# A seven-stage graph network kernel: node places counted by one-hot products, own rows gathered in the first stage, own parts summed in PSUM

## The chip, the cores and the metric

One core of a Trainium2 chip runs the whole program. The metric is the device time of one execution in microseconds (us). Three runs of the kernel before took 5054.97, 5052.55 and 5055.29 us; the median is 5054.97 us.

## The reference, cut to what matters

There are 50000 nodes and 50000 edges, and every row has D = 96 numbers in float32. The edges are sorted by their destination `dst`; `src` is random. Four layers follow each other, each inside `x = layernorm(x + layer(x))`:

```
L0:  h = relu(segsum((x@W1)[src]*w, dst) + x@W1_loop + b1)
     h = relu(segsum((h@W2)[src]*w, dst) + h@W2_loop + b2);   layer = (x+h)/2
L1:  q, k, v, e from x and edge_attr; s = exp(clip(sum(k[src]*q[dst]*e)/sqrt(12)))
     layer = segsum(v[src]*s, dst) / (segsum(s, dst) + 1e-6)
L2:  layer = relu((x + segsum(x[src], dst))@W1 + b1)@W2 + b2
L3:  mean_agg(y) = segsum(y[src], dst)/deg;  layer = (mean_agg(x) + mean_agg(mean_agg(x)))/2
```

Every segment sum needs rows of other nodes: `table[src]`, one gathered row for each edge.

## The kernel before, in words

The list of edges is padded to 50176 = 98 x 512. Work goes in 98 groups of 512 edges or nodes, each laid out as 128 partitions by T = 4 rows. A node that is the destination of some edge is kept at the place of its last edge in the sorted list (the first half of the tables `h_t`, `x1_t`, ...), any other node at its own number (the second half). To know where a source node's row lies, the kernel must turn a node's number into that place.

First comes a preparation. SP loads `src`, `dst` and the weights of the edges, DVE works out flags, first and last slots of each segment and degrees for all edges at once (128 x 392), SP stores them as `meta_t`, `flags_f` and `flags_b`, and it stores a default place for all 50176 nodes into the first two words of each row of `node_t` (L441, 50176 pieces of 8 bytes). SP then loads 18 weights and biases (L468, L470). After that come seven stages, A to G, with a barrier between each two (`finish` and `s_phase`):

- A: for each group of nodes, the part of L0 that needs no neighbour (x@W1_loop, a second product, a layernorm into `x1_t`). GpSimd (POOL) scatters the places, four indirect DMAs of 128 x 8 bytes for each group (L728). SP stores x and the own part x@W1_loop side by side into `node_t`.
- B: for each group of edges POOL gathers source rows with their places (`src_rows`, four indirect DMAs) and the own rows of the destinations with their own part (`wide_rows`, four more). PE turns the weighted source rows (`turn`), DVE does the segmented sum as a scan along the list (L1476), PE multiplies by W1, DVE adds the own part (L1542), ACT applies relu. Beside this B does the own part of the second product of L0, and the whole of layer 2 for nodes that are nobody's destination, with two layernorms.
- C: the second product of L0 on the gathered `h_t`, and the edge features. D: attention. E: layer 2. F and G: the two means of layer 3. C to F gather four times a group, G gathers four times and scatters four times.

Each engine has its own program, written out by hand. `ticks` calls a body once a tick; `at(k)` gives the step of the group that is k ticks old, so the order in the body is the order in which the engine takes steps of groups of different ages. Each step waits for semaphores of other engines (`wait_ge`). Tiles fed by DMA have four slots (DEPTH = 4), other tiles two, and PSUM banks one or two. SP issues the ordinary loads and stores in order, and its `free` waits until a slot's last reader is done. `times` is 4 products, recorded as 8 PE instructions at L344; `times_cols` is one product of 512 columns, recorded as 2 at L350; `turn` is 4 transposes (L332). `ln_newton` are small DVE steps of 128x4, and `ln_apply_act` (L416) are four ACT steps.

Of the kernel before, what the change touches and what calls it, by code (L numbers as in the profile page):

```python
# [16 lines left out]
I32 = mybir.dt.int32  # L17
BF16 = mybir.dt.bfloat16
ALU = mybir.AluOpType
# [11 lines left out]
SRC, DST, WEIGHT, END_DST, START_DST, SLOT, FIRST, INV_DEG, IS_END, HALF_INV = range(10)  # L31
NF = 10
# [6 lines left out]
    "A": dict(x_turned=1, x_cols=1, loop1_done=1, own_part=1, h_rows=1, h_turned=1, h_cols=1, loop2_done=1,  # L39
              half=1, y1=1, ln1_stats=2, ln1_dve=4, ln1_act=2),  # L40
    "B": dict(weighted=1, ids_made=2, scanned=1, src_turned=1, conv_done=1, summed=1, conv_out=1, h_turned=1,
              h_cols=1, loop2_done=1, own_part=1, x2_turned=1, x2_cols=1, mlp1_done=1, mlp_hidden=1,
              mlp2_done=1, y2=1, ln2_stats=2, ln2_dve=4, ln2_act=3, ln1_stats=2, ln1_dve=4, ln1_act=3),
    "C": dict(weighted=1, end_kept=1, scanned=1, src_turned=1, edge_turned=1, edge_cols=1, e_done=1, e_cols=1,
              conv_done=1, summed=1, half=1, y1=1, ln1_stats=2, ln1_dve=5, ln1_act=3),
# [9 lines left out]
    "A": dict(meta_in=1, x_in=1, scattered=4, node_stored=1, h_stored=1, x1_stored=1),  # L55
    "B": dict(meta_in=1, flags_in=1, x_in=1, src_in=4, own_in=4, own_out=1, conv_stored=1, own_part_stored=1,
              x2_stored=1, x3_stored=1, ids_stored=1),
    "C": dict(source_in=1, meta_in=1, flags_in=1, x_in=2, edge_in=1, src_in=4, e_stored=1, x1_stored=1),
# [3 lines left out]
    "G": dict(source_in=1, meta_in=1, index_in=1, x_in=2, src_in=4, scattered=4),  # L62
# [48 lines left out]
def ticks(eng, groups, delay, body):  # L111
# [5 lines left out]
    def tick(n, u, j):  # L117
# [7 lines left out]
        body(at)  # L125

    for n in range(DEPTH * warm):
        tick(n, n % DEPTH, n // DEPTH)
    rounds = (groups - 1) // DEPTH
    assert rounds > warm  # L130
    with eng.Fori(warm, rounds) as j:
        for u in range(DEPTH):
            tick(DEPTH * j + u, u, j)
    for n in range(DEPTH * rounds, groups + delay):
        tick(n, n % DEPTH, n // DEPTH)


def gnn_kernel(nc, a, out):
# [7 lines left out]
    ROW = 2 * (2 + D)  # L146
    X_PART, OWN_PART = slice(2, 2 + D), slice(2 + D, 2 + 2 * D)
# [5 lines left out]
    CH = EP // CHUNKS  # L153
    assert N == E and 0 < NLAST <= GR and NLAST % T == 0 and D < P
# [14 lines left out]
    node_sources = node_t.rearrange("n (h w) -> (n h) w", h=2)  # L169
# [17 lines left out]
    with ExitStack() as ctx:  # L187
# [110 lines left out]
        def f32(tile):  # L298
            return tile.bitcast(F32)
# [1491 lines left out]
```

## Time and profile before

| what | value |
|---|---|
| median of three runs | 5054.97 us |
| the profiled execution | 5047.52 us |
| its span, first to last instruction | 5045.9 us |
| mean granted clock of TensorE | 0.668 of 2.4 GHz |
| busy: PE, DVE, ACT, POOL | 58%, 61%, 46%, 72% |
| POOL instructions that are indirect DMAs | 3528 (9 x 392) |
| preparation, from 0 to the first scatter | 131 us |
| A, B, C, D | 131 to 645, 647 to 1709, 1712 to 2276, 2278 to 2938 us |
| E, F, G | 2940 to 3470, 3472 to 3996, 4000 to 5046 us |

The profile gives one execution. A busy share says how long an engine worked, not whether it set the pace; a stage's pace is its length over 98 groups. POOL issues all indirect DMAs, so its rows give the price of one: the issue on the engine and a pause before it. The granted clock is given in parts of 2.4 GHz, so 0.50 stands for 1.2 GHz.

### The profile page before, as it was taken

Reading aid. Unit: us, or ns where it says so; the run is one execution under the profiler, and the core shown is the slowest. Engines: PE = TensorE matmul, PEld = TensorE weight load, DVE = VectorE, ACT = ScalarE, POOL = GpSimd, SP = SyncE. Lnnn points to the kernel's source line nnn. Section 1 sums busy time; section 2 is a strip of 40 time slices with the busy share of each in tenths; the row PEclk is TensorE's granted clock in tenths of the full one; section 3 lists DMA queues with packets and bytes.
Section 4 is the critical chain, followed back from the end, with each engine's and each line's share of the span. In section 5 each row is a group of like instructions: output and inputs, shape, how many; then the busy total and the mean of one; then the engine's idle time right before and its main releaser. Section 6 shows DMA issues by size and latency. Waiting matters only on the chain.

```text
span 5045.9 us, 93168 instructions
## 1 busy us (share of the span) xinstructions
PE 2944.5 (58%) x13532; PEld 2169.4 (43%) x13532; DVE 3064.4 (61%) x12803; ACT 2334.1 (46%) x6469; POOL 3648.8 (72%) x3549
## 2 busy tenths in 40 slices
PE   0778758888888677777888867774333211111111
PEld 0778746666666555553444445553222211111111
DVE  2566645555555588888999967775555444444443
ACT  0555535555555566664666644544555411111111
POOL 1777777777777577767777657776777677777777
PEclk9776756656566677778999977776555555555555
DMA  9777756666666688885555535555666633333332
GB/s 40 177 198 194 199 150 182 182 182 181 182 181 181 166 233 237 238 222 131 142 141 140 142 97 131 135 133 129 175 175 175 146 83 82 82 81 80 78 75 55
DMA packets 1041662, 748.29 MB, mean 148 GB/s; under 512 B 607016, under 2 KB 976282, under 8 KB 1041454
## 3 DMA queue, kind: packets, MB, share of 16 engines
q1 hardware_dynamic: 880078, 523.05, 41.0%
q0 software_dynamic: 119168, 166.62, 16.5%
q10 hardware_dynamic: 42336, 57.82, 3.2%
q14 instruction: 62, 0.51, 0.0%
q8 instruction: 18, 0.29, 0.0%
HBM read 442.39 MB, written 313.23 MB: 150 GB/s over the span
## 4 chain that ended last, share of the span: by engine, by line
POOL 34%; issue 34%; DVE 9%; DMA 8%; PE 7%; SPq 2%; ACT 2%; POOLq 2%; DVEq 1%; ACTq 0%
POOL deep_rows L722 11%; POOL src_rows L722 8%; POOL wide_rows L722 7%; POOL out_dram L728 5%; POOL node_t L728 3%; DMA deep_rows<-x_t,srcs 3%; PE bank L344 2%; PE bank L332 2%; PE bank L350 2%; DVE ln_st L358 2%; SPq L468 1%; DMA srcs<-source 1%; DVE deep_cols L1476 1%; DMA node_t<-meta 1%; DVE cols L1476 1%
## 5 line engine op out<-in xcount | busy, mean ns | idle before, releaser
L722 POOL DMA_INDIRECT deep_rows<-x_t,srcs x1176 | 1242.3, 1056 | 488.1 <-issue 345.6
L332 PE MATMUL bank<-ident,deep_rows 128*96 128x128 f32 x3136 | 643.7, 354 | 1314.1 <-DMA deep_rows<-mean_t,srcs 858.3
L416 ACT ACTIVATE rows<-rows,ln_s 128x96 f32<-128x96 f32 x1960 | 753.7, 455 | 1040.3 <-DVE ln_s L401 1029.1
L332 PEld LDWEIGHTS bank<-ident,deep_rows 128*96 128x96 f32 x3136 | 469.7, 166 | 1400.8 <-DMA deep_rows<-mean_t,srcs 673.6
L1476 DVE TENSOR_TENSOR_SCAN cols<-flag,cols,bank 96x512 f32<-96x512 bf16 x485 | 616.3, 1271 | 723.9 <-PE bank L332 678.1
L344 PE MATMUL bank<-L_gnn_W,cols 96*128 96x96 f32 (+1 forms) x3136 | 609.6, 366 | 204.6 <-DVE cols L1476 128.9
L344 PEld LDWEIGHTS bank<-L_gnn_W,cols 96*128 96x128 f32 (+1 forms) x3136 | 560.3, 272 | 352.5 <-ACT cols L1272 141.6
L728 POOL DMA_INDIRECT node_t<-meta x392 | 388.9, 992 | 236.3 <-DMA meta<-meta_t 123.9
L722 POOL DMA_INDIRECT deep_rows<-h_t,srcs x392 | 419.8, 1071 | 153.6 <-issue 110.7
L722 POOL DMA_INDIRECT deep_rows<-mean_t,srcs x392 | 399.8, 1020 | 135.7 <-issue 119.8
L332 PE MATMUL bank<-ident,rows 128*96 128x128 f32 x1568 | 366.2, 379 | 224.7 <-ACT rows L1165 119.0
L722 POOL DMA_INDIRECT src_rows<-node_t,meta x392 | 393.5, 1004 | 129.9 <-issue 118.9
L722 POOL DMA_INDIRECT wide_rows<-node_t,meta x392 | 400.8, 1022 | 119.5 <-issue 119.5
L728 POOL DMA_INDIRECT out_dram<-rows,meta x392 | 390.8, 997 | 125.1 <-issue 118.8
L332 PEld LDWEIGHTS bank<-ident,rows 128*96 128x96 f32 x1568 | 254.1, 178 | 473.4 <-DVE rows L1464 202.4
L344 PE MATMUL bank<-L_gnn_W_loop,cols 97*128 97x96 f32 x2352 | 449.4, 357 | 2.9 <-ACT cols L1126 2.1
L344 PEld LDWEIGHTS bank<-L_gnn_W_loop,cols 97*128 97x128 f32 x2352 | 439.6, 278 | 5.9 <-ACT cols L1126 2.6
L358 DVE BATCH_NORM_STATS2 ln_st<-rows 128x6 f32<-128x96 f32 x2352 | 431.8, 250 | 7.0
L1464 DVE TENSOR_TENSOR rows<-src_rows,meta 128x384 f32<-128x384 f32 x98 | 54.9, 561 | 512.1 <-issue 275.9
L416 ACT ACTIVATE deep_rows<-deep_rows,ln_s 128x96 f32<-128x96 f32 x392 | 151.1, 456 | 440.4 <-DVE ln_s L401 435.0
L370 DVE BATCH_NORM_AGGREGATE ln_mv<-ln_st 128x2 f32<-128x6 f32 x3136 | 295.1, 159 | 77.9 <-DVE ln_st L358 72.3
L377 ACT ACTIVATE ln_s<-ln_mv,eps_col 128x4 f32<-128x4 f32 x784 | 227.4, 290 | 246.5 <-DVE ln_mv L370 233.5
(158 smaller groups left out, 5161.8 us busy)
## 6 DMA issues: line engine op xcount, KB each, us to landing
deep_rows<-x_t SPq DMA_DIRECT2D x490, 192.0 KB
x_t<-rows SPq DMA_DIRECT2D x294, 192.0 KB
node_t<-wide_rows SPq DMA_DIRECT2D x98, 388.0 KB
h_t<-rows SPq DMA_DIRECT2D x196, 192.0 KB, 2.6
x_t<-rows ACTq DMA_DIRECT2D x196, 192.0 KB
flag<-flags_b SPq DMA_DIRECT2D x294, 96.0 KB
flag<-flags_f SPq DMA_DIRECT2D x196, 96.0 KB
x_own<-wide_rows SPq DMA_DIRECT2D x98, 192.0 KB
```

Source lines behind the costliest of these rows:

```text
L332: last = pe.transpose(order(psum[bank][0:D, :])[:, :, t], rows[:, t, :], ident[:, :])
L344: last = pe.matmul(rows_of(bank)[:, t, :], lanes(cols)[:, :, t], weight, start=(i == 0), stop=(i == len(products) - 1))
L350: return pe.matmul(psum[bank][0:weight.shape[1], :], weight, cols, start=True, stop=True)
L358: last = dve.bn_stats(ln_tiles[n - 1][0][:, st.s2, t, :], y[:, t, :])
L370: last = dve.bn_aggr(mv[:, st.s2, t, :], stats[:, st.s2, t, :])
L377: act.activation(sc[:, st.s2, 1, :], mv[:, st.s2, :, 1], ACT.Ln, bias=eps_col[:, 0:1]).then_inc(ac.sem, 1)
L416: last = act.activation(result[:, t, :], y[:, t, :], ACT.Identity, bias=sc[:, st.s2, 6, t:t + 1], scale=sc[:, st.s2, 5, t:t + 1])
L468: sp.dma_start(tile[0:D, 0:D], a[n]).then_inc(s_weights, 16)
L722: pool.indirect_dma_start(out=tile, out_offset=None, in_=table, in_offset=bass.IndirectOffsetOnAxis(ap=index, axis=0), bounds_check=table. ...
L728: pool.indirect_dma_start(out=table, out_offset=bass.IndirectOffsetOnAxis(ap=index, axis=0), in_=tile, in_offset=None, bounds_check=scale ...
L1464: dve.tensor_tensor(result[:, st.s2], rows, weight, ALU.mult).then_inc(s["weighted"].sem, 1)
L1476: dve.tensor_tensor_scan(order(result[0:rows, slot(st), :]), order(flag[0:rows, st.s, :]), order(data), initial=initial, op0=ALU.mult, op1 ...
```

## The change: what it does

- The table of default places and the scatters are gone. In the first 56 ticks of A, DVE makes for 7 x 128 edges of each tick two one-hot tiles in bf16, of the low 8 bits and of the high bits of `dst` (14 instructions of 128x256 and 128x196), and PE multiplies them into one PSUM bank (14 products), which ends as a 98 x 512 histogram of `dst`. After DVE's tick 56 `find_places` scans it once, adds what lies before each row of it (one product on PE), and makes the places, in some 20 DVE instructions of 98x512. ACT stores them into `node_t` with one DMA of 50176 pieces of 8 bytes.
- In A, POOL gathers the own rows x[dst] from the input (four a group, 384 bytes a row), SP stores them as `x_own`. SP copies x into `node_t` from DRAM to DRAM. The other work of A starts eight ticks later (LAG). Its layernorm is applied on ACT, not on DVE, and it also keeps the variance of each row for B.
- In B the four gathers of `wide_rows` are gone. SP loads `x_own`, PE turns it, ACT copies it to SBUF, and PE adds its product with W1_loop to that with W1 in the same bank, so DVE's addition goes. The first layernorm of B becomes a multiplication by a factor that is worked out once for all rows. The own part of L0's second product goes from B to C.
- In C, SP loads the rows of `h_t` in the place of `own_part`, PE turns them, ACT copies them, and PE sums both products in the bank; DVE's addition goes.
- A meta row has 7 words, not 10. D to G are otherwise as they were.

```diff
+    ROW = 2 + D
+    X_PART = slice(2, 2 + D)
+    SPLIT = C // HOT // DEPTH
...
-            sp.wait_ge(s_pool_const, 6)
-            sp.dma_start(node_t[:, 0:2].rearrange("(p c) f -> p c f", p=P), f32(node_row)[:, :, :])\
-                .then_inc(s_tables_out, 16)
...
+            sp.dma_start(node_t[N:EP, X_PART], a["x"][0:EP - N, :]).then_inc(s_tables_out, 16)
...
-                    free((sg["scattered"], st.back(DEPTH)))
+                    free((sg["src_in"], st.back(DEPTH)))
...
+                        sp.dma_start(node_t[0:(NG - 1) * GR, X_PART].rearrange("(g n) d -> g n d", n=GR)[st.g],
+                                     nodes_in.rearrange("(g n) d -> g n d", n=GR)[st.g])\
+                            .then_inc(sg["copied"].sems[st.s], 16)
+                if st := at(3):
+                    save(st, sg["own_out"], sg["src_in"], flat(own[:, st.s]), x_own)
+                if st := at(LAG):
...
+                if st := at(LAG + 3):
...
+                if st := at(LAG + 6):
...
-                    scatter(pool, node_places, meta[:, st.s, t, END_DST:END_DST + 1],
-                            f32(meta[:, st.s, t, SLOT:SLOT + 2]), sg["scattered"], st, ROW // 2)
+                    gather(pool, own[:, st.s, t, :], a["x"], meta[:, st.s, t, DST:DST + 1], sg["src_in"], st)
...
-                if old:
+                if old := st.back(DEPTH):
                     pool.wait_ge(*sb_["weighted"].of(old))
                     pool.wait_ge(*sb_["ids_made"].of(old))
                 settle(pool)
                 for t in range(T):
-                    gather(pool, src_rows[:, st.s, t, :], node_sources, meta[:, st.s, t, SRC:SRC + 1],
-                           sb_["src_in"], st)
-                if old:
-                    pool.wait_ge(*sb_["summed"].of(old))
-                    pool.wait_ge(*sb_["own_out"].of(old))
-                    settle(pool)
-                for t in range(T):
-                    gather(pool, wide_rows[:, st.s, t, :], node_t, meta[:, st.s, t, DST:DST + 1],
-                           sb_["own_in"], st)
+                    gather(pool, src_rows[:, st.s, t, :], node_t, meta[:, st.s, t, SRC:SRC + 1], sb_["src_in"], st)
...
+            def count(st):
+                pe.wait_ge(s_hot, st.g + 1)
+                for i in range(HOT):
+                    first = isinstance(st.g, int) and st.g == 0 and i == 0
+                    last = isinstance(st.g, int) and st.g == C // HOT - 1 and i == HOT - 1
+                    for half in range(2):
+                        done = pe.matmul(psum[1][0:NG, half * LO:(half + 1) * LO], hot_hi[:, st.s2, i, half, :],
+                                         hot_lo[:, st.s2, i, :], start=first and half == 0,
+                                         stop=last and half == 1)
+                done.then_inc(s_hot_in, 1)
...
+                    pe.wait_ge(*sb_["own_cols"].of(st))
+                    if old := st.back(1):
+                        pe.wait_ge(*sb_["conv_out"].of(old))
+                    times(pe, 3, (seg[0:D, st.s2], w["L0_gnn_W1"][:, :]),
+                          (xo_c[:, st.s2], w["L0_gnn_W1_loop"][:, :])).then_inc(sb_["conv_done"].sem, 1)
...
+                    pe.wait_ge(*sb_["own_in"].of(st))
+                    if old := st.back(1):
+                        pe.wait_ge(*sb_["own_cols"].of(old))
+                    turn(pe, 5, xo[:, st.s]).then_inc(sb_["own_turned"].sem, 1)
...
+                    pe.wait_ge(*sc["own_cols"].of(st))
+                    if old := st.back(2):
+                        pe.wait_ge(*sc["half"].of(old))
+                    times(pe, 6 + st.s2, (seg[0:D, st.s2], w["L0_gnn_W2"][:, :]),
+                          (h_c[:, st.s2], w["L0_gnn_W2_loop"][:, :])).then_inc(sc["conv_done"].sem, 1)
...
+                    pe.wait_ge(*sc["own_in"].of(st))
+                    if old := st.back(1):
+                        pe.wait_ge(*sc["own_cols"].of(old))
+                    turn(pe, 1, ho[:, st.s]).then_inc(sc["own_turned"].sem, 1)
...
+            def store_places():
+                act.wait_ge(s_places, PLACES_ALL)
+                act.dma_start(node_t[:, 0:2].rearrange("(p c) f -> p c f", p=NG), f32(places)).then_inc(s_places_out, 16)
+            ticks(act, NG, 4, phase_a, SPLIT + 1, store_places)
...
+            def one_hots(st):
+                if old := st.back(2):
+                    dve.wait_ge(s_hot_in, old.g + 1)
+                for i in range(HOT):
+                    c = bass.ds(st.g * HOT + i, 1)
+                    dve.tensor_scalar(hot_lo[:, st.s2, i, :], iota_lo[:, :], lo[:, c], None, ALU.is_equal)
+                    last = dve.tensor_scalar(hot_hi[:, st.s2, i, :, :], iota_hi[:, :, :], hi[:, c], None,
+                                             ALU.is_equal)
+                last.then_inc(s_hot, 1)
...
+                    dve.wait_ge(*d.of(st, 3))
+                    dve.scalar_tensor_tensor(t1, v, 1.0, r, ALU.mult, ALU.mult).then_inc(d.sem, 1)
+                    dve.wait_ge(*d.of(st, 4))
+                    dve.scalar_tensor_tensor(spread[:, bass.ds(st.g, 1), :].rearrange("p g t -> p (g t)"), t1, 1.0, r,
+                                             ALU.mult, ALU.mult).then_inc(d.sem, 1)
+                    ln_newton(dve, sg, 1, st, 3)
...
+                made_by(dve.tensor_copy(hist, psum[1][0:NG, :]))
+                dve.tensor_scalar(taken, hist, 0.0, None, ALU.is_gt)
+                dve.tensor_reduce(hist_sum, hist, AX.X, ALU.add).then_inc(s_places, 1)
+                made[0] += 1
+                dve.memset(rank_sum[:, :], 1.0)
+                ones_row = ones[0:NG, 0:1].to_broadcast([NG, GR])
+                made_by(dve.tensor_tensor_scan(upto, ones_row, hist, initial=0.0, op0=ALU.mult, op1=ALU.add))
+                dve.wait_ge(s_before, 1)
+                made_by(dve.tensor_scalar(end_no.bitcast(I32), upto, psum[5][0:NG, 0:1], -1.0, ALU.add, ALU.add))
+                made_by(dve.scalar_tensor_tensor(first_no.bitcast(I32), end_no.bitcast(I32), 1.0, hist, ALU.add,
+                                                 ALU.subtract))
+                place(end_no)
+                place(first_no)
+                choose(0, end_no)
+                choose(1, first_no)
+                assert made[0] == PLACES_ALL
+            ticks(dve, NG, 4, phase_a, SPLIT, find_places)
...
+                    dve.tensor_tensor(x2[:, st.s], x1[:, st.s],
+                                      spread_r[1][:, bass.ds(st.g, 1), :].rearrange("p g t -> p (g t)").unsqueeze(2)
+                                      .to_broadcast([P, T, D]), ALU.mult).then_inc(sb_["x2_made"].sem, 1)
...
-                if st := at(2):
-                    dve.wait_ge(*sb_["own_in"].of(st))
-                    dve.wait_ge(*sb_["conv_done"].of(st))
-                    if old := st.back(2):
-                        dve.wait_ge(*sb_["conv_out"].of(old))
-                    dve.tensor_tensor(hsum[:, st.s2], rows_of(3), wide_rows[:, st.s, :, OWN_PART], ALU.add)\
-                        .then_inc(sb_["summed"].sem, 1)
```

## Rows read from the trace of the kernel before

**Rows 1.** Windows: length; busy PE, PEld, DVE, ACT, POOL; clock; DMA share; GB/s.
```profile
131.00:645.00 514.00, 401.87 (x2352) 386.95 (x2352) 309.14 (x1568) 278.67 (x686) 388.89 (x392) 0.72 0.75 192
647.00:1709.00 1062.00, 843.09 (x3724) 682.44 (x3724) 539.69 (x2940) 592.22 (x1666) 794.29 (x784) 0.61 0.65 176
1712.00:2276.00 564.00, 417.11 (x1764) 285.37 (x1764) 448.83 (x1764) 334.64 (x882) 419.79 (x392) 0.71 0.85 227
2278.00:2938.00 660.00, 543.48 (x2352) 268.26 (x2352) 636.03 (x1960) 397.27 (x980) 455.43 (x392) 0.97 0.52 135
```

**Rows 2.** Groups of instructions, POOL's indirect DMAs in stages A, B and C.
```profile
L728 POOL DMA_INDIRECT node_t<-meta x310 | 307.6, 992 | 94.6 <-issue 88.5 <-DMA meta<-meta_t 6.1
...
L722 POOL DMA_INDIRECT wide_rows<-node_t,meta x304 | 310.4, 1021 | 92.6 <-issue 92.6
...
L722 POOL DMA_INDIRECT deep_rows<-h_t,srcs x364 | 391.0, 1074 | 111.0 <-issue 102.4 <-DMA srcs<-source 7.3 <-DVE rows L1464 1.2
```

**Rows 3.** Timeline of the preparation: start, duration, engine, line.
```profile
35.89 0.68 SPq L441 DMA_DIRECT2D node_t<-node_row  x1
...
43.24 71.06 SPq L468 DMA_DIRECT2D L_gnn_W<-in_L_gnn_W_dram  x2
...
64.88 0.53 DVE L1409 COPY meta_all<-halo 128x392 int32<-128x392 int32 x1 [10.04 <-issue]
...
88.25 0.52 DVE L1455 TENSOR_SCALAR meta_all<-meta_all 128x392 f32<-128x392 f32 x1
...
120.35 0.37 SPq L473 DMA_DIRECT2D meta_t<-meta_all  x1
...
131.05 1.16 POOL L728 DMA_INDIRECT node_t<-meta  x1 [116.93 <-DMA meta<-meta_t]
```

**Rows 4.** DMA issues: size and time from issue to landing.
```profile
node_t<-node_row SPq DMA_DIRECT2D x1, 392.0 KB, 83.3
```

**Rows 5.** Groups of DVE's instructions in stage A (200 to 600 us).
```profile
L408 DVE TENSOR_SCALAR rows<-rows,ln_mv,ln_s 128x96 f32<-128x96 f32 x308 | 82.8, 347 | 11.6 <-DVE ln_s L395 10.4 <-issue 0.2
...
L392 DVE SCALAR_TENSOR_TENSOR ln_s<-ln_s 128x4 f32<-128x4 f32 x77 | 12.8, 166 | 2.7
```

**Rows 6.** Timeline of the preparation: two DVE instructions with one scalar per partition.
```profile
81.65 0.42 DVE L1448 TENSOR_SCALAR work<-work,small 128x392 f32<-128x392 f32 x1
81.99 0.42 DVE L1449 TENSOR_SCALAR work<-work,small 128x392 f32<-128x392 f32 x1
```

**Rows 7.** Timeline of PE in stage A, granted clock 1.00 there.
```profile
629.60 1.03 PE L344 MATMUL bank<-L_gnn_W_loop,cols 97*128 97x96 f32 x8
630.46 0.60 PE L332 MATMUL bank<-ident,rows 128*96 128x128 f32 x4
630.90 1.03 PE L344 MATMUL bank<-L_gnn_W_loop,cols 97*128 97x96 f32 x8
```

**Rows 8.** Timeline of PE in stage D, granted clock near 1.00.
```profile
2599.43 1.02 PE L350 MATMUL bank<-heads,head_sum 96*104 96x512 f32 x2
2600.29 1.02 PE L350 MATMUL bank<-deep_cols,L_gnn_Wv 97*104 97x512 f32 x2
2602.18 1.10 PE L350 MATMUL bank<-deep_cols,L_gnn_Wk 97*96 97x512 f32 x2 [0.87 <-DVE heads L1630]
```

**Rows 9.** Timeline of PE in stage B, granted clock 0.50 there.
```profile
1000.53 3.56 PE L344 MATMUL bank<-L_gnn_W,cols 97*128 97x96 f32 x16
1003.89 1.91 PE L350 MATMUL bank<-cols,L_gnn_W 97*96 97x512 f32 x2
1005.60 1.06 PE L332 MATMUL bank<-ident,rows 128*96 128x128 f32 x4
1006.45 1.06 PE L332 MATMUL bank<-ident,deep_rows 128*96 128x128 f32 x4
```

**Rows 10.** Groups of ACT's instructions in stage B (800 to 1600 us).
```profile
L416 ACT ACTIVATE deep_rows<-deep_rows,ln_s 128x96 f32<-128x96 f32 x304 | 117.2, 456 | 332.2 <-DVE ln_s L401 326.7 <-DVE ln_s L395 5.5
...
L1148 ACT ACTIVATE cols<-bank 96x512 f32<-96x512 f32 x76 | 44.3, 582 | 0.0
```

**Rows 11.** What reads or writes `node_t`: duration in ns, minimum, median, maximum.
```profile
L728 POOL DMA_INDIRECT node_t<-meta x392: 975/977/1338, 131.1 to 638.3; - x196
```

More of the change, by code:

```diff
@@ L108, in of, with ticks, tick @@
         return self.sems[st.s], self.bases[st.s] + 16 * self.per * (st.h + 1)
-def ticks(eng, groups, delay, body):
+def ticks(eng, groups, delay, body, split=None, then=None):
     warm = -(-(delay + DEPTH) // DEPTH)
-    def tick(n, u, j):
+    def tick(n, u, j, early):
         def at(k):
@@ L123, in at, with loop @@
             return Step(g, s, j + (u - k - s) // DEPTH, groups)
-        body(at)
+        if split is None:
+            body(at)
+        else:
+            body(at, early)
+    def loop(first, end, early):
+        with eng.Fori(first, end) as j:
+            for u in range(DEPTH):
+                tick(DEPTH * j + u, u, j, early)
     for n in range(DEPTH * warm):
-        tick(n, n % DEPTH, n // DEPTH)
+        tick(n, n % DEPTH, n // DEPTH, True)
     rounds = (groups - 1) // DEPTH
     assert rounds > warm
-    with eng.Fori(warm, rounds) as j:
-        for u in range(DEPTH):
-            tick(DEPTH * j + u, u, j)
+    if split is None:
+        loop(warm, rounds, False)
+    else:
+        loop(warm, split - 1, True)
+        for n in range(DEPTH * (split - 1), DEPTH * split):
+            tick(n, n % DEPTH, n // DEPTH, True)
+        then()
+        loop(split, rounds, False)
     for n in range(DEPTH * rounds, groups + delay):
-        tick(n, n % DEPTH, n // DEPTH)
+        tick(n, n % DEPTH, n // DEPTH, False)
 def gnn_kernel(nc, a, out):
@@ L196, in gnn_kernel @@
         deep_rows = [sb(f"deep_rows{i}", [P, DEPTH, T, D]) for i in range(4)]
-        wide_rows = sb("wide_rows", [P, DEPTH, T, ROW])
-        src_rows = sb("src_rows", [P, DEPTH, T, 2 + D])
+        src_rows = sb("src_rows", [P, DEPTH, T, ROW])
+        hot_lo = sb("hot_lo", [P, 2, HOT, LO], BF16)
+        hot_hi = sb("hot_hi", [P, 2, HOT, 2, NG], BF16)
+        iota_lo = sb("iota_lo", [P, LO], BF16)
+        iota_hi = sb("iota_hi", [P, 2, NG], BF16)
+        later = sb("later", [NG, NG])
+        spread = sb("spread", [P, NG, T])
+        spread_r = [sb(f"spread_r{i}", [P, NG, T]) for i in range(2)]
         end_mask = sb("end_mask", [P, DEPTH, T])
@@ L299, in f32 @@
             return tile.bitcast(F32)
+        hi, lo = rank_tmp[:, 0:C], rank_tmp[:, C:2 * C]
+        (hist, upto), (end_no, first_no) = ([tile[0:NG, i, :] for i in range(2)] for tile in head_tiles[:2])
+        places = head_tiles[2][0:NG].rearrange("p i c -> p (i c)").rearrange("p (c f) -> p c f", f=2).bitcast(I32)
+        hist_sum = small[0:NG, 8:9]
+        node_no = rank_neg[0:NG, 0:GR].bitcast(I32)
         def word(st, f):
@@ L518, in _ @@
             sg = signals("A")
-            nodes = wide_rows
+            own, nodes = deep_rows[:2]
             half, h, y1, x1 = row_tiles[:4]
@@ new lines, in phase_a @@
+                if st := at(3):
+                    save(st, sg["own_out"], sg["src_in"], flat(own[:, st.s]), x_own)
+                if st := at(LAG):
+                    old = st.back(DEPTH)
+                    free((sg["x_turned"], old), (sg["y1"], old))
+                    if isinstance(st.g, int) and st.g == NG - 1:
+                        sp.dma_start(flat(nodes[0:NLAST // T, st.s]),
+                                     a["x"][(NG - 1) * GR:N, :].rearrange("(p t) d -> p (t d)", t=T))\
+                            .then_inc(sg["x_in"].sems[st.s], 16)
+                    else:
+                        load_rows(st, sg["x_in"], nodes, nodes_in, st.g)
@@ L1444, in _ @@
             step(dve.memset(small[:, 6:7], 0.0))
+            assert done[0] == PREP_CARRY
             dve.wait_ge(s_prep_pe, 5)
```

427 lines of the change are left out of this document (220 added, 207 removed).

## The prediction

> **What bounds the kernel now.** I read the table of stages first, then the windows [rows 1], then POOL's groups [rows 2]. A takes 514/98 = 5.24 us a group, B 1062/98 = 10.84, C 5.76, D 6.73. One indirect DMA costs POOL its own time plus a pause of some 0.305 us: 992 + 305 ns in A, four of them 5.19 us; 1021 + 305 in B, eight 10.6; 1074 + 305 in C, four 5.5. So A, B and C run at POOL's pace, and the reader is to see that the sum of four or eight issues nearly fills the stage's tick. D does not (DVE is busy 636 of 660 us). The preparation has another bound: at 35.89 us SP issues the 50176 pieces of 8 bytes, which take 83.3 us to land [rows 4]; SP's weight loads behind them stand 71.06 us, DVE once waits 10.04 us for nothing that the profile names, and the first scatter starts at 131.05 though DVE's last instruction was at 88.25 [rows 3].
>
> **The change part by part.** All sums are made in the profiled execution (5047.52 us, span 5045.9), and it lies 7.5 us below the median of the three runs.
>
> Preparation. Without the 50176 pieces SP is free at once: 18 loads, some 7 us. DVE works from about 45 us. Its block from L1409 to L1455 took 23.9 us [rows 3]; 11 instructions of 0.4 to 0.9 us leave it and 4 of about 0.4 come in, net -4.6. It ends near 66 us. From SP's L473 to POOL's first took 10.7 us [rows 3]. A starts near 78 us, 53 earlier. Bounds: 0 gained if something else held SP, 60 at most.
>
> A, the dense work's DVE. Before, DVE was busy 309/98 = 3.15 us a group [rows 1]. L408 goes (82.8/77 = 1.07), three steps of 0.166 come [rows 5]: 2.6 us. The one-hots are not in the trace. Their bounds: a 128x4 step costs 0.166, and the nearest form, a TENSOR_SCALAR of 392 float32 with a scalar per partition, starts 0.34 us after its like [rows 6]. 14 times this is 2.3 to 4.8 us. The widths are 196 and 256 in bf16, between the two, so I take 0.24 each: 3.4. A counting tick costs DVE 6.0 us, more than POOL's 4 x (1.02 + 0.305) = 5.3 to 5.4.
>
> A, PE. At the full clock eight L344 instructions take 0.86 us and four transposes 0.44 [rows 7]; at 1.2 GHz 1.68 (half of 3.36) and 0.85 [rows 9]. The dense part of A is 16 and 8: 2.6 or 5.1 us. A product of 256 bf16 columns is not in the trace either; between a transpose of 128 columns (0.11; cold 0.21) and one L350 instruction of 512 (0.43; cold 0.86) [rows 7 to 9], I take 0.11 warm, 0.21 cold, the lower end, since one pass of 256 columns is nearest to a transpose's one pass of 128; 14 are 1.5 or 3.0. Together 4.1 us warm, under DVE, but 8.1 cold, over it. Before, A ran at a mean clock of 0.72 [rows 1], so some ticks are cold. I take 6.6 us a tick for the 56 ticks, from 5.4 to 8.5.
>
> A, order. SP stays at most three groups ahead of the landed gathers (its store of own rows), and loads x for a group eight ticks later; so the dense work starts after six groups, 32 us. Also SP's tick n waits for dense tick n-10, so a slow DVE holds SP, and through the missing meta loads POOL. Then: 32 + 56 x 6.6 + 12 for `find_places` (20 instructions at about 0.6) = 414 us until dense tick 56 is done. POOL then has about 32 groups left, 171 us. When it ends, 11 SP ticks of dense work remain, at ACT's pace: 2.84 - 0.5 + 4 x 0.386 = 3.9 [rows 1, 10], with waits 4.2, makes 46. Before, this tail was 8 us. Sum 631. ACT's DMA of 50176 pieces starts near dense tick 60. Alone it took 83 us; the 200 us left of A have about a quarter of the DMA engines free (share 0.75 [rows 1]), 50 us, so it is not hidden wholly: I take +20 (0 to 70). A: 651 us against 516 from start to start, B starts at 729 instead of 647: +82 in all.
>
> B. POOL's four gathers fall away: 10.84 goes to 5.3. Late next is PE, whose work is the same as before: 24 L344 instructions, 2 of L350 and 12 transposes. Warm that is 3 x 0.86 + 0.86 [rows 8] + 3 x 0.44 = 4.8 us, cold 3 x 1.68 + 1.71 + 3 x 0.85 = 9.3 [rows 9]. There is a wait in each tick: PE turns x2, then the own rows, last in a tick, and begins the next with the product that needs their copy. ACT has two copies of 0.58 [rows 10] to make from the first of these turns on, 1.31 us with the hops, PE covers 0.44: 0.87 us idle. A cycle is 5.7 warm, 10.2 cold. The nearest rows for the clock are D's: PE busy by much, with one gap of 0.87 us in 6.5, at 0.97 [rows 1, 8], whereas B before had long gaps after fast stretches. I take 6.2 us, nearest to warm. DVE was busy 540/98 = 5.5 [rows 1]; the first layernorm's 12 instructions and the addition take 2.2 away, the new multiplication brings 0.6: 3.9. ACT was busy 6.0 and loses the own part's copies, 4 x 0.386 and two roots, net 2.5: 3.5. SP has eight DMAs in place of nine. All three are hidden under 5.7. B: 98 x 6.2 + 17 for filling = 625 against 1065: -440. Bounds 5.4 to 10.2 a group, 545 to 1020.
>
> C. New: 8 L344 instructions and 4 transposes on PE, a copy of 0.58 on ACT; DVE loses 0.55. PE is 2 x 0.86 + 0.86 + 3 x 0.44 = 3.9 warm, 7.6 cold, with the same wait for the copy of own rows at 0.85. Warm this hides under POOL's 5.7; cold it does not (8.5). The mean clock was 0.71. I take 6.1 a group, 600 against 566: +34; bounds 0 and +270.
>
> D to G. Nothing moves there; meta rows of 28 bytes make DMA no longer. 0. The factors for B are nine small instructions of 128x392 beside the first gathers: 0.
>
> Sum: +82 - 440 + 34 = -324; 5047.5 - 324 = 4723 us, and 7.5 us more for the median: 4731 us.
>
> DVE's one-hots touch a rule. POOL's scatters in A took 975 at least, 977 ns in the median and 1338 at most [rows 11], beside L408, a TENSOR_SCALAR from SBUF to SBUF; so the trace shows no lasting delay. The Trainium skill, page "SBUF — State Buffer", section "Who interferes with whom", says that DVE in a two-port mode and GpSimd exclude each other for the whole instruction, and counts `tensor_scalar` among such. By that rule the one-hots would stop POOL's descriptor writing, which is a rival below; the trace disagrees so far.
>
> **The rivals.**
> 1. The big ACT DMA holds SP's queue as it held SP's own in the preparation. For: 71 us of block [rows 3]. Against: it comes by another queue. POOL lives on its four loaded meta tiles for 21 us, then waits some 50. 4731 + 50 = 4781 us.
> 2. One-hots at the low bound and PE warm, so POOL bounds all three stages: A -56 x 1.2 = -67, B at 5.4 -78, C at 5.7 -39: 4547 us. For: PE hidden in D at 0.97. Against: A and C at 0.72 and 0.71.
> 3. DVE's one-hots keep POOL from its work: 5.35 + 3.4 = 8.75 us a counting tick, 56 x 2.15 = +120: 4851 us.
> 4. The other side: PE stays at 1.2 GHz in A, B and C. Its price is the cold cycle: A 56 x (8.1 - 6.6) = +84, B 98 x (10.2 - 6.2) = +392, C 98 x (8.5 - 6.1) = +235: 5442 us, slower than before. It decides once B's and C's cold ticks outweigh the 324 us, that is from about half of all ticks cold. For: B ran at 0.61 though PE was busy 79% [rows 1]. Against: there each fast stretch ended in waiting for gathered rows, which now come twice as often.
> 5. The gathers don't vanish or another queue (SP) takes their place in B, at 8.5 us a group: 4955 us.
>
> The second rule concerns rival 1. In the preparation, SP's loads stood 71.06 us behind the 50176 pieces in the same queue [rows 3]. The Trainium skill, page "DMA: Bandwidth & Descriptors", section "Issuing engines are not separate DMA queues", says that transfers of different issuers end on the same 16 DMA engines and interleave. By that rule the pieces would take a share and not block, which is my forecast; no row of before shows two issuers with such a DMA.
>
> **How the numbers follow.** Forecast 0.45, rival 1 0.22, rival 2 0.13, rival 3 0.07, rival 4 0.06, rival 5 0.05, and 0.02 that nothing is gained. The likeliest's own range is 4650 to 4810. The range for 8 in 10 leaves out rivals 4 and 5 and the last part of rival 2: 4590 to 4910. Faster by over 0.2% (10 us, about what can be told from no change) 0.91, within 0.2% 0.02, slower 0.07, which is rival 4 and a little more.
>
> **What would show it.** POOL's first indirect DMA near 78 us and no SP instruction of 70 us there. In A, ticks of 6.6 us until about 480 us, DVE's TENSOR_SCALAR mean and step; a second period of 5.4; a tail of 46 us without POOL. SP's longest instruction after ACT's big DMA: short, or 50 us and more. B ending 625 us after its start, with PE busy over 80%, a granted clock over 0.9 and a wait of 0.8 us on ACT's copy before L344. C near 600 us. POOL with 3136 indirect DMAs at 1.0 to 1.07 us. The forecast is wrong if B's clock stays near 0.5, if B's tick is set by POOL, or if A's scalar instructions take over 0.34 us each.

## The result, and the profile after

The changed kernel took 4943.98 us (median of 4 runs, 4941.75 to 4944.41), the kernel before 5054.95 us beside it (5052.55 to 5055.29): ratio 0.9781, 95% interval 0.9764 to 0.9798. It is faster by 111 us. The forecast was 4731 us, with 4590 to 4910 as its range; the gain is a third of the forecast one and the time lies outside the range.

The first view is that of one line's instructions: count, then minimum, median and maximum in ns, then first to last start. POOL's gathers mark where each stage begins. The kernel after:

```profile
L753 POOL DMA_INDIRECT deep_rows<-in_x_dram,meta x392: 991/997/1361, 80.3 to 934.0; - x196
L753 POOL DMA_INDIRECT src_rows<-node_t,meta x392: 991/997/1374, 992.9 to 1571.5; - x196
L753 POOL DMA_INDIRECT deep_rows<-h_t,srcs x392: 991/997/1682, 1609.3 to 2156.5; - x196
L753 POOL DMA_INDIRECT deep_rows<-x_t,srcs x1176: 991/997/2259, 2188.0 to 3890.0; - x196
```

And the kernel before, of which only A's row stands in [rows 11]:

```profile
L722 POOL DMA_INDIRECT src_rows<-node_t,meta x392: 1000/1004/1047, 650.0 to 1676.7; - x196
L722 POOL DMA_INDIRECT deep_rows<-h_t,srcs x392: 1000/1004/1917, 1717.3 to 2255.2; - x196
L722 POOL DMA_INDIRECT deep_rows<-x_t,srcs x1176: 998/1004/2243, 2280.8 to 3985.7; - x196
```

Start to start, and from D's start to the end of the span (4942.6 after, 5045.9 before):

| part | before | after | moved | forecast |
|---|---|---|---|---|
| preparation | 131.1 | 80.3 | -51 | -53 |
| A | 519 | 913 | +394 | +135 |
| B | 1067 | 616 | -451 | -440 |
| C | 564 | 579 | +15 | +34 |
| D to G | 2765 | 2755 | -10 | 0 |
| sum | | | -103 | -324 |

Four parts came out within 20 us of their forecast; what is missing is in A, which is 259 us longer than forecast. Windows of the kernel after, columns as in [rows 1]: the whole of A, its counting part, B, C and D.

```profile
80.00:990.00 910.00, 534.29 (x3138) 505.81 (x3138) 406.49 (x2247) 369.06 (x980) 395.50 (x392) 0.73 0.58 128
150.00:690.00 540.00, 321.31 (x1918) 305.09 (x1918) 262.63 (x1467) 186.53 (x507) 211.20 (x211) 0.75 0.41 113
990.00:1575.00 585.00, 493.12 (x3621) 414.88 (x3622) 413.80 (x1692) 376.45 (x936) 399.02 (x392) 0.97 0.80 215
1578.00:2170.00 592.00, 463.95 (x2991) 365.49 (x2992) 398.67 (x1693) 385.70 (x997) 418.37 (x392) 0.90 0.81 218
2172.00:2832.00 660.00, 541.63 (x2364) 267.45 (x2363) 634.41 (x1951) 396.97 (x980) 435.69 (x392) 0.98 0.51 136
```

In the counting part no engine is busy for more than 60% of the time, and DMA's share is 0.41: nobody works all the time, so the engines wait for each other. The waits of that stretch (total, times, longest in us) say how:

```profile
ACT cols L1179 <- PE bank L365: 353.0, 51, 7.5
POOL deep_rows L753 <- DMA meta<-meta_t: 274.6, 49, 6.6
DVE rows L1539 <- ACT rows L449: 249.2, 51, 5.2
PEld bank L926 <- DVE hot_hi L1555: 227.0, 51, 5.1
PE bank L926 <- DVE hot_hi L1555: 218.6, 51, 5.0
```

Each wait of the compute engines comes 51 times in 540 us, once in 10.6 us: a ring of DVE, PE, ACT and DVE again. POOL waits for meta rows, that is for SP, which waits for the dense ticks. One tick in order of time, kernel after:

```profile
402.33 0.56 DVE L1539 SCALAR_TENSOR_TENSOR rows<-deep_rows,rows 128x384 f32<-128x384 f32 x1 [5.04 <-ACT rows L449]
402.93 0.74 DVE L391 BATCH_NORM_STATS2 ln_st<-rows 128x6 f32<-128x96 f32 x4
...
404.14 0.25 DVE L1554 TENSOR_SCALAR hot_lo<-iota_lo,rank_tmp 128x256 bf16<-128x256 bf16 x1
...
406.56 0.27 DVE L1555 TENSOR_SCALAR hot_hi<-iota_hi,rank_tmp 128x196 bf16<-128x196 bf16 x1
...
406.88 3.22 PE L926 MATMUL bank<-hot_lo,hot_hi 128*98 128x256 bf16 x14 [3.51 <-DVE hot_hi L1555]
...
409.90 1.06 PE L365 MATMUL bank<-ident,rows 128*96 128x128 f32 x4
...
410.99 0.59 ACT L1179 ACTIVATE cols<-bank 96x512 f32<-96x512 f32 x1 [7.03 <-PE bank L365]
411.49 1.53 ACT L449 ACTIVATE rows<-rows,ln_s 128x96 f32<-128x96 f32 x4
...
413.05 0.56 DVE L1539 SCALAR_TENSOR_TENSOR rows<-deep_rows,rows 128x384 f32<-128x384 f32 x1 [5.06 <-ACT rows L449]
```

The reader is to go round: DVE's statistics and 14 one-hots (402.33 to 406.83) release PE's 14 products; behind them in PE's order stands the turn of h; ACT's copy of h's columns waits for it; behind the copy in ACT's order stands the layernorm, which the change took from DVE to ACT; and DVE's next mix, ahead of the next one-hots, waits for a layernorm. That layernorm's own inputs had been ready since about 408 us, when DVE's last Newton step ended. The ring is 10.7 us long, though DVE's work in one tick is 5.7 us and PE's 7.

### The profile page after: what moved, and what is told of

It is laid out like the page before. It is cut to its first block, busy times and chain, and to the rows that moved or that the text cites. A ratio compares the mean times of both kernels' runs of the same rounds, so it can differ in the third digit from the quotient of the medians.

```text
span 4942.6 us, 95092 instructions
## 1 busy us (share of the span) xinstructions
PE 2777.8 (56%) x15494; PEld 2102.3 (43%) x15494; DVE 3000.1 (61%) x12233; ACT 2270.0 (46%) x6177; POOL 3229.5 (65%) x3161
## 4 chain that ended last, share of the span: by engine, by line
issue 28%; PE 25%; POOL 16%; DVE 16%; DMA 7%; ACT 5%; DVEq 1%; POOLq 1%; SPq 1%; ACTq 0%
POOL deep_rows L753 11%; PE bank L377 11%; POOL out_dram L759 5%; PE bank L365 5%; PE bank L383 5%; ACT rows L449 4%; DVE cols L1528 3%; PE bank L926 3%; DMA deep_rows<-x_t,srcs 2%; DVE ln_st L391 2%; DMA deep_rows<-in_x_dram 2%; DVE deep_cols L1528 1%; DVE rows L1539 1%; DVE ln_mv L403 1%; DVE hot_lo L1554 1%
## 5 line engine op out<-in xcount | busy, mean ns | idle before, releaser
L365 PE MATMUL bank<-ident,deep_rows 128*96 128x128 f32 x4312 | 758.7, 323 | 1452.0 <-DMA deep_rows<-mean_t,srcs 853.3
L449 ACT ACTIVATE rows<-rows,ln_s 128x96 f32<-128x96 f32 x2352 | 905.5, 456 | 1079.1 <-DVE ln_s L434 1067.5
L365 PEld LDWEIGHTS bank<-ident,deep_rows 128*96 128x96 f32 x4312 | 570.4, 150 | 1541.1 <-DMA deep_rows<-mean_t,srcs 665.9
L753 POOL DMA_INDIRECT deep_rows<-in_x_dram,meta x392 | 395.5, 1009 | 495.1 <-DMA meta<-meta_t 354.7
L377 PEld LDWEIGHTS bank<-L_gnn_W,cols 96*128 96x128 f32 (+1 forms) x3136 | 463.8, 206 | 419.1 <-DVE cols L1528 169.6
L377 PE MATMUL bank<-L_gnn_W_loop,cols 97*128 97x96 f32 x3136 | 569.6, 301 | 0.7 <-ACT cols L1179 0.7
L753 POOL DMA_INDIRECT deep_rows<-h_t,srcs x392 | 418.4, 1067 | 166.6 <-issue 123.3
L1539 DVE SCALAR_TENSOR_TENSOR rows<-deep_rows,rows 128x384 f32<-128x384 f32 x196 | 108.5, 554 | 402.0 <-ACT rows L449 391.8
L926 PE MATMUL bank<-hot_lo,hot_hi 128*98 128x256 bf16 x784 | 175.1, 412 | 218.6 <-DVE hot_hi L1555 218.6
L926 PEld LDWEIGHTS bank<-hot_lo,hot_hi 128*98 128x98 bf16 x784 | 147.3, 196 | 232.6 <-DVE hot_hi L1555 227.0
L365 PE MATMUL bank<-ident,rows 128*96 128x128 f32 x1176 | 219.0, 318 | 43.5 <-DVE rows L1516 30.3
```

Of the source, the lines that this page charges most:

```text
L365: last = pe.transpose(order(psum[bank][0:D, :])[:, :, t], rows[:, t, :], ident[:, :])
L377: last = pe.matmul(rows_of(bank)[:, t, :], lanes(cols)[:, :, t], weight, start=(i == 0), stop=(i == len(products) - 1))
L449: last = act.activation(result[:, t, :], y[:, t, :], ACT.Identity, bias=sc[:, st.s2, 6, t:t + 1], scale=sc[:, st.s2, 5, t:t + 1])
L753: pool.indirect_dma_start(out=tile, out_offset=None, in_=table, in_offset=bass.IndirectOffsetOnAxis(ap=index, axis=0), bounds_check=table. ...
L926: done = pe.matmul(psum[1][0:NG, half * LO:(half + 1) * LO], hot_hi[:, st.s2, i, half, :], hot_lo[:, st.s2, i, :], start=first and half == ...
L1539: dve.scalar_tensor_tensor(y[:, st.s2], own, 1.5, half[:, st.s2], ALU.mult, ALU.add)\
```

## The experiments

My theory was this ring. The main rival was the amount of work (one-hots on DVE and products on PE), which no order would change. In the three sets of runs the kernel before took 5036.9, 5037.8 and 5035.5 us, so the changed kernel's ratio of 0.9781 is about 4927 us there; it was itself run only in the first set. So ratios are compared below, not times; a point is a hundredth of the time before, 50 us. The traces of the later sets show where part of the difference lies: from the last counting product to B's first gather the changed kernel took 308 us, and every version that keeps the store of the places took 278 to 293, also those whose edits leave that stretch alone (288 with own rows early, 293 with a seventh of the counting). So a stretch of A in the changed kernel's trace is compared with a later one with some 15 to 20 us of doubt. As one measure of the counting I take PE's first to last product (L926), divided by its 56 ticks: 118.5 to 685.4 us in the changed kernel, 10.1 us a tick (the first ones, before the ring has filled, are shorter than 10.7).

**ACT's order in A.**

```
-   h_cols copy (waits for PE's turn of h)
    layernorm of L449 (waits for DVE's Newton steps)
+   h_cols copy
```

> The changed kernel with one edit: in stage A, ACT applies the layernorm of the group four ticks old before it copies the turned h, not after. Measured in the changed kernel: a counting tick lasts 10.7 us, though DVE has some 6 us of work in it and PE 8. Theory 'ring': the tick is a ring through three engines: DVE one-hots 2.7, PE's 14 products 3.0, turn of h 0.85, ACT's copy and its layernorm queued behind it 2.3, then DVE's mix (which waits for that layernorm to free y1), statistics 1.85, and the next one-hots. The edit takes the turn and the products out of the ring. What is left is DVE one-hots 2.7, small steps 1.3, ACT's layernorm 1.7, DVE 1.85: 7.5 us a tick, or PE's 8.1 if its clock is at 1.2 GHz. 56 ticks times 2.6 to 3.2 us: 145 to 180 us less, 4765 to 4800 us. Rival 'work': the tick is set by the amount of work of PE or by products that wait for one-hots (two tiles only), so order does nothing: 4944 us within 10. The one that I hold: ring.

Measured 4749.53 us, ratio 0.9423 (0.9407 to 0.9438), 3.6 points (180 us, 145 to 180 expected) under the changed kernel's, with no instruction less. The counting tick is 7.2 us. The layernorm no longer stands behind the copy, so the turn and the products are out of the ring. The work rival, which forecast no change, falls.

**PE's order in A.** The same ring, cut at another link:

```
-   counting products of the tick
    turn of h
+   counting products of the tick
```

> The changed kernel with one edit: in stage A, PE does the 14 counting products after the turn of h, not before. No work is removed. Theory 'ring': this cuts the same ring at another link (the turn of h no longer waits for one-hots), so the same 7.5 to 8.2 us a counting tick remain, and 4765 to 4800 us, as with ACT's order changed. Rival 'work': no difference, 4944 us within 10. If it gains much less than the other edit, the ring runs elsewhere than I say.

Measured 4755.64 us, ratio 0.9441 (0.9425 to 0.9458), tick 7.2 us: nearly the same gain (3.4 points) from another engine's order. The products became faster too. The first row is of the changed kernel, the second of this one:

```profile
L926 PE MATMUL bank<-hot_lo,hot_hi x784: 270/418/451, 118.5 to 685.4; 128*98 128x256 bf16 x196
```

```profile
L926 PE MATMUL bank<-hot_lo,hot_hi x784: 272/273/452, 118.2 to 520.5; 128*98 128x256 bf16 x196
```

**A seventh of the counting work.** The loops over HOT = 7 columns make only the last; so only a seventh of the edges is counted.

```
-   for i in range(HOT):
+   for i in range(HOT - 1, HOT):
```

> The changed kernel with two one-hot instructions and two products in each counting tick in place of 14 and 14. Its histogram counts a seventh of the edges, so most places are the default ones. Ring: the ring loses 6/7 of 2.66 and of 3.0 us, 10.7 becomes 5.8 us, near POOL's 5.3: 56 ticks times 4.9 is 270 us less, 4670 us. Work (DVE 3.7, PE 5.5 at 1.2 GHz): POOL would set 5.4 a tick, 300 us less. It also shows what A costs with nearly no counting: about 600 us.

Measured 4679.05 us (one run). The tick is 5.7 us (117.6 to 437.0), the ring's 5.8 rather than POOL's 5.4. The ring is still there, only shorter: between 150 and 430 us DVE waits 49 times for ACT's layernorm, 111 us in all. So 5.7 us is what these orders take with little counting, and no floor for other orders.

**No store of the places in A.** The kernel stores default places in the preparation and skips ACT's big DMA (L1189); the counted places are made and not stored.

```
-   act.dma_start(node_t[:, 0:2]..., f32(places)).then_inc(s_places_out, 16)
+   act.sem_inc(s_places_out, 16)
...
+   sp.dma_start(node_t[:, 0:2]..., f32(node_row)[:, :, :]).then_inc(s_tables_out, 16)
```

> The changed kernel with ACT's store of the places left out of A; in its stead SP stores a default place for each node in the preparation, as the kernel before did, so all sources are read from the second halves of the tables. If the 50176 pieces of 8 bytes took DMA time from A's other transfers, A's ticks behind the counting fall from 8.4 us (16 ticks, 719 to 855 us) to POOL's 5.4: 48 us less in A. The preparation gets its block back: the first POOL DMA near 131 us in place of 80. Total near 4944 us. If the slow ticks there had another cause (order, x loaded late), A stays as it is and the total is 4990 us.

Measured 4936.85 us (one run). The preparation takes 123.8 us instead of 80.3, since 50176 pieces of 8 bytes stand again in SP's queue (its weight load behind them took 60.03 us). From the last counting product to B's first gather there are 249 us (727.9 to 976.6) instead of 308 (685.4 to 992.9), 59 us less. The fairer neighbour is the version with a seventh of the counting, of the same set and with the same orders: 293 us (437.0 to 730.4). Against it the store costs A 44 us, near the 48 expected, and that is what the pieces cost in the preparation (123.8 against 80.3). Where it bites shows in the windows of 725 to 825 us, first of the changed kernel, then of this one:

```profile
725.00:825.00 100.00, 54.57 (x264) 51.32 (x264) 28.95 (x167) 43.83 (x115) 43.48 (x44) 0.58 1.22 140
```

```profile
725.00:825.00 100.00, 79.82 (x419) 76.04 (x419) 55.88 (x273) 64.34 (x169) 61.33 (x61) 0.62 0.71 190
```

With the store under way POOL issues 44 gathers in 100 us, without it 61; the DMA engines' share is 1.22 against 0.71. The second window still holds 20 us of `find_places`. Counted from the same point, 39.6 us after the last counting product, it is 77 gathers without the store and 48 with it in the version with a seventh of the counting. What is slow are the loads and stores: from there to the end of A PE waits 79 us for loads of x in the changed kernel, 60 with a seventh of the counting, and 20 without the store.

**All three orders in A.** ACT's and PE's as above, and DVE's Newton steps ahead of its one-hots.

```
+   Newton steps of the layernorm, L434 the last
    one_hots(at(0))
-   Newton steps of the layernorm
```

> Changed kernel with three reorderings in stage A and no work taken away: ACT's layernorm ahead of its copy of h's columns, PE's counting products behind its turn of h, and DVE's Newton steps of the layernorm ahead of its one-hots. The first two alone left a tick of 7.3 us with a second ring: DVE one-hots 2.66, Newton steps 1.3, ACT layernorm 1.5 and 0.2 to start, DVE mix and statistics 1.85. Ring theory: with the Newton steps first, the one-hots cover ACT's 1.7 us, and what is left is DVE's own work, 2.66 + 1.3 + 1.85 = 5.8 us, with small pauses 6.0 a tick; 56 x (7.3 - 6.0) = -73 us against the two single reorderings (4750): 4677 us, 4660 to 4700. Rival (PE's work at 1.2 GHz, 8.1 us in a cold tick, or POOL's pace with the SP coupling sets what is left): 4735 to 4755.

Measured 4707.01 us, ratio 0.9345 (0.9331 to 0.9359): 0.8 points better than one order alone, where 1.5 were expected, and outside the 4660 to 4700 us expected. The tick is 6.55 us, not 6.0. The trace shows ticks of two lengths, 7.67 and 5.67 us, the long ones with a wait:

```profile
299.78 0.55 DVE L1539 SCALAR_TENSOR_TENSOR rows<-deep_rows,rows 128x384 f32<-128x384 f32 x1
...
307.45 0.56 DVE L1539 SCALAR_TENSOR_TENSOR rows<-deep_rows,rows 128x384 f32<-128x384 f32 x1 [1.89 <-ACT rows L449]
...
313.12 0.55 DVE L1539 SCALAR_TENSOR_TENSOR rows<-deep_rows,rows 128x384 f32<-128x384 f32 x1
```

```profile
299.91 2.91 PE L926 MATMUL bank<-hot_lo,hot_hi 128*98 128x256 bf16 x14 [3.73 <-DVE hot_hi L1555]
```

Just before the long tick PE has stood 3.73 us waiting for one-hots (its products start at 299.91), and again 3.22 us before 313.26, ahead of the next long one. A third ring, over two ticks, was left; my 6.0 was wrong. The last experiment tests it.

**The Newton steps alone.** The same edit on the changed kernel, without the two others. Here it lengthens the first ring, where the steps ran beside PE's products.

> Changed kernel with one reordering in stage A: DVE's Newton steps ahead of its one-hots. Alone, this lengthens the chain that sets the tick: the one-hots, on which PE's products, the turn of h, ACT's copy and ACT's layernorm hang in that order, start 1.3 us later after DVE's statistics; before, the Newton steps ran beside PE's products. Ring theory: tick 10.7 + 1.3 = 12.0 us, 56 x 1.3 = +73, 5017 us (4995 to 5030), slower, although the same edit on top of the two others should gain 73. Rival (DVE's amount of work, the same in both orders, sets the tick): 4944 us. Rival (the layernorm wait alone matters, so earlier Newton steps help in any place): 4870 to 4900.

Measured 4986.42 us, ratio 0.9909 (0.9888 to 0.9930), slower than the changed kernel by 1.3 points (64 us, 73 expected; 42 us if the medians of the different sets are compared as they stand); the tick is 11.3 us, 1.2 longer where 1.3 were expected. With ACT's and PE's orders beside it the tick fell from 7.2 to 6.55 us instead (no run has those two without this one, so its share is not apart). Of the theories stated only the ring forecasts the slower time.

**Own rows early in B and C.**

```
+   B: turn of own rows (PE), copy of own rows (ACT)
    B: turn of x2, copy of x2
-   B: turn of own rows, copy of own rows
```

C likewise, with the edge rows in x2's place.

> Changed kernel, stage A as it is; in B and C PE turns the own rows before its other row tile (x2 in B, the edge rows in C), and ACT copies them first. No work is taken away. In B PE waits 0.87 to 0.92 us a tick before the product that reads ACT's copy. Theory that this wait is on B's path: 98 x about 0.5 us = -45 us in B (the turn put between covers one copy), and -10 to -40 us in C, where POOL's 5.7 is near: 4860 to 4890 us. Rival (another engine is next, DVE's or SP's ring of the same length, or PE's clock eats it): 4930 to 4945. Other rival: the copy of x2, now the later one, is read first and the wait only changes its name: 4940 to 4960.

Measured 4864.32 us, ratio 0.9661 (0.9646 to 0.9675): 1.2 points (60 us) better, as expected (54 to 84). B takes 582 us from start to start (970.6 to 1552.5) instead of 616, and C 555 (to 2107.4) instead of 579. One tick of PE in B, changed kernel first:

```profile
1280.28 0.46 PE L377 MATMUL bank<-L_gnn_W,cols 96*128 96x96 f32 x2 [0.96 <-ACT cols L1225]
...
1287.89 0.43 PE L377 MATMUL bank<-L_gnn_W,cols 96*128 96x96 f32 x2 [0.86 <-DVE cols L1528]
```

```profile
1280.17 0.46 PE L377 MATMUL bank<-L_gnn_W,cols 96*128 96x96 f32 x2 [0.49 <-DVE cols L1528]
...
1285.84 0.46 PE L377 MATMUL bank<-L_gnn_W,cols 96*128 96x96 f32 x2 [0.57 <-DVE cols L1528]
...
1291.51 0.46 PE L377 MATMUL bank<-L_gnn_W,cols 96*128 96x96 f32 x2 [0.58 <-DVE cols L1528]
```

The wait for ACT's copy is gone, a shorter one for DVE's scan is left, and the cycle is 5.67 us. Over B as a whole the copy came last in the smaller part of the ticks: in the changed kernel (1000 to 1550 us) PE's idle time before this product is put down 23 times to ACT's copy (21.3 us) and 67 times to DVE's scan (53.7 us); in this version (980 to 1510) 92 times to the scan (49.1 us).

**Dense work two ticks behind the gathers' meta rows, not eight,** alone on the changed kernel.

```
-LAG = 8
+LAG = 2
```

> Changed kernel, and SP loads x two ticks behind the gathers' meta rows, not eight; every order as in the changed kernel. Theory: the dense work starts some 32 us sooner, the counting of 10.7 us a tick ends as much sooner, and the tail of A without POOL (45 to 55 us) shrinks by about 6 ticks of 4.2 = 25 us. As the ring of counting ticks sets A's pace here, both add: 4944 - 32 - 25 = 4887, 4875 to 4905. Rival (the tail alone counts, since POOL and the places' DMA take back what starts earlier, as in the full combination, where the last gather of A came at 702 us with either): 4915 to 4925. No effect: 4944.

Measured 4895.27 us, ratio 0.9720 (0.9704 to 0.9736): 0.6 points (31 us), half of what was expected, nearest to the rival. The counting ends 31 us sooner (654.1), the last gather only 20 (914.5), and B's first gather follows it by 31 us instead of 59. So A's end moved by 47 us between the two traces, and B to G are as long as before. The set explains the rest: in the version with own rows early, whose stage A is unchanged, B also starts 22 us sooner than in the changed kernel's trace. Without these, 25 us are left, near the 31 of the ratios.

**All together, and then the third ring cut.** The first of these has the three orders, own rows early and LAG = 2.

> All reorderings together (three in A, own rows early in B and C), and SP loads x two ticks behind the gathers' meta rows, not eight, so that the dense work of A trails the gathers by less: before, 32 us pass before the first dense tick and the tail after the last gather is 45 to 55 us. Theory that all of these are on the path and add up: 4677 (three orders) - 60 (own rows early) - 25 to -40 (tail 6 ticks of 4.2 us shorter, start of counting not before POOL's): 4590 us, 4560 to 4620. Rival (the tail is hidden behind the places' store, or SP's queue waits for dense ticks sooner and stops POOL): 4620 to 4680.

Measured 4633.44 us, ratio 0.9199 (0.9187 to 0.9212), outside the 4560 to 4620 expected and inside the rival's range. But 30 us of the 43 above the expected 4590 are those that the three orders had already missed (4707 for 4677), so this doesn't show the rival's cause. Its counting tick is still 6.6 us (81.7 to 449.9). The second adds one line: PE multiplies the one-hots of the tick before.

```
-   if counting:
-       count(at(0))
+   if counting and (st := at(1)):
+       count(st)
```

> The version with all reorderings and SP's x loads two ticks behind, and one change more: PE multiplies the one-hots of the tick before, not those of the same tick. In the version before this, counting ticks alternated between 5.65 and 7.7 us (mean 6.65 from 56 ticks in about 370 us), and in each long one PE stood 3.7 us for DVE's one-hots, then ACT for PE, then DVE 1.9 us for ACT's layernorm. Theory that this is a third ring over two ticks: PE never waits for one-hots, every tick is DVE's own 5.65 us, 56 x 0.9 = -50 us in the counting; the places' DMA and the groups behind it stay: 4633 - 50 = 4583, 4570 to 4605. Rival (the mean of 6.65 is set by something else, POOL's pace with its pauses or the DMA engines): 4625 to 4640.

Measured 4588.73 us, ratio 0.9104 (0.9091 to 0.9116), as expected (4570 to 4605), the fastest of all and 447 us under the kernel before. Its rows of L926 and of A's gathers:

```profile
L926 PE MATMUL bank<-hot_lo,hot_hi x784: 272/273/448, 91.6 to 412.2; 128*98 128x256 bf16 x196
...
L753 POOL DMA_INDIRECT deep_rows<-in_x_dram,meta x392: 991/997/1531, 79.2 to 665.3; - x196
```

The tick is 5.7 us and is now DVE's own work: DVE is busy 225 of 250 us (150 to 400), and no wait for another engine is left on it. That it is as long as with a seventh of the counting in the old orders is a meeting of two different limits: there it was a ring, here it is one engine's sum. What the tick would be with new orders and less counting, no run shows. A takes 615 us from start to start (79.2 to 693.8), where 651 were forecast for the changed kernel.

## Why the prediction was wrong, step by step

**The failed step** is "A counting tick costs DVE 6.0 us" and "I take 6.6 us a tick for the 56 ticks, from 5.4 to 8.5". Each engine's own sum was near: 14 one-hots took 2.7 us (3.4 taken), 14 products 1.7 us at 2.4 GHz and 3.2 at 1.2 GHz (1.5 and 3.0 taken). I took the tick from the largest sums, between DVE's 6.0 and PE's 8.1 at the lower clock. The measured tick was 10.1 to 10.7 us, outside the bounds, because it is the length of a dependency ring and not of one engine's work. Three things in the change made the ring: `mix` now waits for `ln1_act` where it waited for `ln1_dve`; ACT's order puts the layernorm last, behind a copy that hangs on PE's turn of h; and PE's order puts that turn behind the products. The runs above cut the second and the third, each alone, and either cut gave 3.4 to 3.6 points; that `mix` is the first link is read from the trace (5.06 us of waiting for L449) and was not cut by itself. For B I had followed such a chain (PE's turn, ACT's copies, PE's product), and its length came out right; for A I did not. The price: the counting with `find_places` ended near 703 us instead of 492, 211 us late.

**The places' store** was taken at +20 (0 to 70) and cost 44 to 59, inside its bounds. With the tail, B's start came 290 us after the counting instead of 237, 53 us more. The 211 and the 53 make 264 us, which is B's start at 993 instead of 729.

**Right:** the preparation (-51 against -53; the first gather at 80.3 for 78; SP's weight load took 0.81 us where it was 71.06 in [rows 3]). B: 616 us for 625, PE's idle 0.86 and 0.96 us in the two ticks shown for 0.87 (more often put down to DVE's scan than to ACT's copy, on which I had it), the clock 0.97 for "over 0.9" where [rows 1] had 0.61. C: 579 for 600. D to G nearly unmoved. 3136 indirect DMAs on POOL.

**The rivals.** 1, ACT's DMA blocks SP's queue: SP's longest instruction while it ran took 3.13 us; the store costs its time by slowing the loads and stores beside it. The Trainium skill, page "DMA: Bandwidth & Descriptors", section "Issuing engines are not separate DMA queues", says that transfers of different issuers share the same 16 engines; the runs agree, with 48 gathers against 77 from the same point of the work. 2, POOL bounds all stages: not in A, where it waited 275 us for meta rows; and in B and C a new order of PE and ACT alone shortened the stage (616 to 582 us and 579 to 555), so POOL did not set their pace. 3, the one-hots keep POOL from its work: the changed kernel can hardly tell, since POOL mostly waits for meta rows while they run; of the 211 gathers from 150 to 690 us only 6 touch one. The fastest version can: of its 176 gathers from 150 to 400 us, 79 lie for over four fifths of their time beside one-hots, and they take 1.01 us in the mean and 1.07 at most, like others. The Trainium skill, page "SBUF — State Buffer", section "Who interferes with whom", has DVE and GpSimd exclude each other in a two-port mode; no run here shows that for these instructions, and no trace says in which mode they run. 4, PE stays at 1.2 GHz: B at 0.97 and C at 0.90 refute it; A's counting part ran at 0.75. 5, the gathers did vanish. The time of rival 5, 4955 us, is near the measured one by accident only: its place would have been B.

The case that happened was in none of the six. The range was too narrow for a change that reorders three engines' instruction lists.

## What to carry to other kernels

In this kernel the tick was the longest of the engines' sums only once no ring across engines was longer. After a change in order, or when work moves to another engine, start at one instruction and follow "waits for" and "stands behind" until you are back at it one tick later, adding durations. No engine busy for more than 60% and several waits with the same count were the signs of it here. Then an independent instruction moved ahead of a waiting one, or work taken a tick later, can gain without less work: one order gave 3.6 points, all of A's orders and the later products a tick of 5.7 us. The place decides: the Newton steps moved forward made the tick 1.2 us longer while the first ring stood.

## What the hardware showed that was not expected

- In the ring PE also ran at the lower clock. In the windows below (changed kernel, the tick shown above), PE is busy 0.47 us of 3.9, and then runs its products and the turn of h at a granted clock of 0.50:

```profile
402.90:406.80 3.90, 0.47 (x5) 0.31 (x3) 3.70 (x23) 1.06 (x3) 0.00 (x0) 0.84 0.55 155
406.90:409.90 3.00, 3.00 (x15) 2.85 (x15) 0.81 (x5) 0.00 (x0) 1.65 (x2) 0.50 0.56 148
```

  The 14 products take 3.22 us there and 1.69 at a clock of 1.00 in the version with all orders, so at the lower clock the ring is about 1.5 us longer in the products alone. Over the counting part the clock was 0.75; it was 0.84 and 0.86 with one order changed, and 0.93 in the fastest version. That the waiting is the cause is likely but not shown: with a seventh of the counting the tick was 5.7 us and PE busy for 80% of it, and the clock was 0.69.
- A `TENSOR_SCALAR` of 196 or 256 bf16 columns with one scalar per partition starts 0.19 us after the one before, so 14 take 2.7 us; the float32 form of 392 columns took 0.34 [rows 6].
- The 50176 pieces of 8 bytes took 83.3 us to land in the preparation [rows 4] and delay A there by 43.5 us (80.3 to 123.8); sent while gathers run they cost A 44 us. So moving them beside other work gained next to nothing: the version with the store in the preparation took 4936.85 us, where the changed kernel's ratio gives 4927.
